# Gated cross attention and a routed feed-forward layer: routing work shared out otherwise between the shared expert's last 16 units, and the tile loop's entry reordered

## The chip, the cores and the metric

The kernel runs on one core of a Trainium2 chip. The metric is device time in microseconds (us). Three timed runs of the kernel before gave 618.29, 621.5 and 621.91 us, a median of 621.5 us.

## The reference

The input `x` is 4 batches of 512 tokens of width 512, the context 4 x 512 x 256. Two residual steps follow each other; all of it is float32.

```python
# step 1: attention among context positions, applied to the layer norm of x
query, key = ctx @ Wq.T + bq, ctx @ Wk.T + bk            # width 128
attention = softmax(query @ key.T)                         # 512 x 512 per batch
x = x + tanh(g_xattn) * einsum('bln,bmn->blm', layernorm(x), attention)
# step 2: a mixture of experts on the layer norm of the new x, 2048 tokens
scores = sigmoid(X @ gate_w.T)                             # 8 experts
_, idx = top_k(scores + router_bias, 2)
w = scores at idx, divided by their sum
out  = sum over the two experts of w * (silu(X @ W1[e]) * (X @ W3[e])) @ W2[e]   # 512 -> 352 -> 512
out += (silu(X @ sw1.T) * (X @ sw3.T)) @ sw2.T             # shared expert, hidden width 704
x = x + tanh(g_ffn) * out
```

## The kernel before, in words

Tokens are handled in tiles of 128. A float32 product is made of three passes with split operands (`product3`): the high part times high, high times low, low times high. The high part is a copy that ScalarE (ACT) makes, the low part a difference that VectorE (DVE) makes, so each operand of TensorE (PE) goes through both.

The program has three stages. In the first, attention of the four batches runs in an order written out by hand, and the shared expert's units for the first two batches are woven in. In the second ("the 16 units" here, `SOLO = 16`) the shared expert runs on the last two batches. The shared hidden width of 704 is cut in two halves of 352, and a unit is one tile of tokens with one half: units 0 to 7 are batch 2, units 8 to 15 batch 3. In the third stage (`routed`) the tokens are gathered by expert into tiles of 128 rows, here 37 tiles, each of which goes through its expert's up products, gate and down product; GpSimd (POOL) adds the result to the output with an indirect DMA and gathers the rows of a later tile with another.

A unit has these steps. PE: `last_up(i, 0)` (12 matmuls into `b_h1`), `turn_g(i - 1)` (transposes of the previous unit's `g`), `last_up(i, 1)` (12 matmuls into `b_h3`), `last_down(i - 1)` (9 matmuls). ACT: `hidden(i)` (the tanh, line 590), then `gT_hi(i - 1)`. DVE: one `shared_step(i)`, which is `half(i)` (line 770), `gT_lo(i - 1)` (lines 781 and 783), `shared_product(i)` (line 776) and `add_last(i - 2)` (line 790). `last_down(i - 1)` on PE waits for `gT_lo(i - 1)`, so for DVE to have come as far as `shared_step(i)`.

The routing of the tokens is computed while the 16 units run. It is a chain of small DVE operations: `top_two` picks experts from `score`, which ACT makes from the logits (`scores`); `mask` goes to PE, which counts with it (`rank`, after `last_up(6, 0)`); the counts give each expert's first tile (`first`, `begin`), each token's slot (`slot_f`, `row_of`, `tile_of`), and one-hot matrices (`rows_one_hot`, `tiles_one_hot`), which PE multiplies (`rows_of_tiles`, 16 matmuls, in units 11 and 14) into the list of rows of each tile; `tile_tab` is a table of where each tile's weights lie. DVE works in program order. The routing is cut into pieces, and each piece stands in DVE's stream between two `shared_step` calls. A piece here is named by the step that it follows.

The third stage is a loop on each engine whose bounds are partly read from memory: `n_used`, the number of tiles in use, is loaded into a register (`value_load`), as is the place of a tile's weights (`r`, `r0`). `s_yacc` counts the shared expert's sums that DVE has added; `YACC` is their full number, which the last `add_last` brings.

Of the kernel before, what the change touches and what calls it, by code (L numbers as in the profile page):

```python
# [11 lines left out]
TB = L // P  # L12
# [14 lines left out]
RT = 60  # L27
# [4 lines left out]
LT = 2 * TT // 4 * 4  # L32
# [45 lines left out]
YACC = Y0 + 1  # L78
# [8 lines left out]
def flamingo_kernel(nc, x, ctxT, wqk, bqk, rbias, gates, wall, out, xn_dram):  # L87
# [12 lines left out]
    with ExitStack() as es:  # L100
# [470 lines left out]
        def _(act):  # L571
# [20 lines left out]
            def gT_hi(u):  # L592
                act.wait_ge(s_gT_ps, u + 1)
                a.activation(gT_h[:, :, :].rearrange("p c n -> p (c n)")[:, 0:2 * P], b_gT[:, 0:2 * P], ACT.Copy)
                a.activation(gT_h[0:FCH[2], 2, :], b_gT[0:FCH[2], 2 * P:3 * P], ACT.Copy).then_inc(s_gT_h, 1)  # L595
# [102 lines left out]
            for q in range(1, SOLO):  # L698
                hidden(u0 + q)
                if q == 4:  # L700
                    scores(later)
                gT_hi(u0 + q - 1)

# [45 lines left out]
        def _(dve):  # L749
# [163 lines left out]
            shared_step(3)  # L913
            shared_step(4)
            dve.wait_ge(s_score, 3)
# [8 lines left out]
            v.tensor_tensor(mask[:, :].rearrange("p (t e) -> p t e", t=TT), one_hot[0][:, :, :], one_hot[1][:, :, :], ALU.add).then_inc(s_mask, 1)  # L924
            shared_step(5)

# [6 lines left out]
            link(v.tensor_scalar(weighted[:, :, :], weighted[:, :, :], tg[:, 1:2], None, ALU.mult), base)  # L933
            shared_step(6)

# [9 lines left out]
            total = incl[:, TT - 1:TT, :].rearrange("p o e -> p e o")  # L945
            shared_step(7)

# [20 lines left out]
            link(v.tensor_scalar(first_r[:, :], first[:, :], float(P), None, ALU.mult), base)  # L968

            link(v.tensor_tensor(cnt[:, :, :], incl[:, :, :], cnt[:, :, :], ALU.subtract), base)  # L970
            link(v.tensor_tensor(cnt[:, :, :], cnt[:, :, :], over(first_r[:, :], TT), ALU.add), base)
# [36 lines left out]
            shared_step(10)  # L1008
            shared_step(11)
            dve.wait_ge(s_tab_ps, 1)  # L1010
            rows_one_hot(1)

# [13 lines left out]
            link(v.tensor_tensor(stepped[:, :, :], passed[:, :, :], over(short[:, 0:E - 1], RC), ALU.mult), base)  # L1026
            link(v.tensor_reduce(begun, stepped[:, :, :], AX, ALU.add), base)
            shared_step(12)
            tiles_one_hot(1)

            v.tensor_scalar(tile_i[:, 0, :], expert, 2.0, None, ALU.add)
# [12 lines left out]

            shared_step(13)
            shared_step(14)
# [49 lines left out]
        def _(pe):  # L1096
# [166 lines left out]
            for i in range(1, SOLO):  # L1263
                last_up(i, 0)
                if i == 6:
                    rank()
                if i in (11, 14):
                    rows_of_tiles((i - 11) // 3)
                turn_g(u0 + i - 1)
                last_up(i, 1)  # L1270
                last_down(i - 1)
# [8 lines left out]
            pe.wait_ge(s_route, 1)  # L1280
            turn_x(0, 16)
            r = pe.value_load(tile_tab[0:1, IN_RING, 0:1], min_val=SLOT[0], max_val=SLOT[-1])
            xh, xl = (x[:, :, :].rearrange("p c n -> p (c n)") for x in (xT_h, xT_l))
# [7 lines left out]
            last_down(SOLO - 1)  # L1291
            pe.wait_ge(s_yacc, YACC)

            def routed(t, k, landed):
# [8 lines left out]
                up(1, r, xh, xl)  # L1303
                r0 = pe.value_load(tile_tab[0:1, IN_RING, bass.ds(t, 1)], min_val=SLOT[0], max_val=SLOT[-1])
                pe.wait_ge(s_ycp, t + 1)
                down(t + 2 * TT, r0, k % 2, True, True).then_inc(s_y, 1)

            n_used = pe.value_load(used[0:1, :], min_val=LT, max_val=RT)
            with pe.Fori(0, LT // 4) as j:
# [43 lines left out]
```

## Time and profile before

| What | us |
|---|---|
| median of three timed runs | 621.5 (618.29 to 621.91) |
| the profiled execution | 618.4 |
| its span in the profile | 616.6 |
| PE busy | 575.5 (93% of the span) |
| DVE busy | 308.9 (50%) |
| ACT busy | 233.3 (38%) |
| POOL busy | 177.2 (29%) |

The profile takes one execution apart. Its own time is 618.4 us, 1.8 us over the span, and 3.1 us under the median of the timed runs. The granted TensorE clock had a mean of 0.972. The time line of the span is 0 to 616.6 us: the 16 units lie between about 222 and 346 us, the loop over the routed tiles between 350 and 607 us. A row of the time line gives the start, the length, the engine, the line and the operation, and in brackets the idle time of the engine before it with what ended it.

### The profile page before, as it was taken

What the parts mean: (1) busy time and instruction counts of PE and PEld (TensorE: products, weight loads), DVE (VectorE), ACT (ScalarE), POOL (GpSimd) and SP (SyncE); (2) the same over time, 40 slices, a digit from 0 to 9 for tenths busy, and PEclk for the clock granted to TensorE, in tenths of its full rate; (3) what the DMA queues carried; (4) which work ended last, traced back from release to release, by engine and by line L of the source; (5) the groups of instructions that cost most, each with busy time, mean ns of one, the idle gap of its engine ahead of it and who ended that gap; (6) DMA issues with size and microseconds to landing.
All of it is one profiled execution on the core that took longest, in us unless ns stands there. A gap on an engine that the chain in (4) does not pass through costs nothing.

```text
span 616.6 us, 10967 instructions
## 1 busy us (share of the span) xinstructions
PE 575.5 (93%) x3250; PEld 521.2 (85%) x3251; DVE 308.9 (50%) x673; ACT 233.3 (38%) x471; POOL 177.2 (29%) x170
## 2 busy tenths in 40 slices
PE   6888999999999999998979799999999999999993
PEld 5677898889889899987868699988999898999992
DVE  2877754665443415579573244444444444444442
ACT  3776443536211311111101245444454444544542
POOL 2696400010030060000003034343434443344332
PEclk8799999999999969999989899999999999999997
DMA  8981200002031150002332445747444665434443
GB/s 308 408 295 68 90 15 1 1 35 92 12 137 44 54 195 2 1 0 88 129 146 67 144 110 95 204 84 214 77 92 87 196 159 137 88 68 72 93 76 52
DMA packets 21520, 65.31 MB, mean 106 GB/s; under 512 B 2672, under 2 KB 2928, under 8 KB 20592
## 3 DMA queue, kind: packets, MB, share of 16 engines
q0 software_dynamic: 10432, 27.46, 20.9%
q1 hardware_dynamic: 11056, 37.44, 16.5%
q8 instruction: 18, 0.29, 0.2%
q14 instruction: 14, 0.11, 0.1%
HBM read 46.28 MB, written 18.61 MB: 105 GB/s over the span
## 4 chain that ended last, share of the span: by engine, by line
PE 70%; DMA 10%; DVE 6%; POOL 5%; issue 4%; ACT 2%; SPq 0%; ACTq 0%; POOLq 0%; DVEq 0%
PE bank L1104 44%; PE bank L1136 19%; DMA out<-ysb,row_idx 5%; DMA xs<-xn_dram,row_idx 4%; PE bank L1126 3%; PE bank L1276 2%; PE bank L1111 2%; POOL ring_l L501 2%; POOL out L554 2%; DMA gate_in<-gates 1%; DVE acc L790 1%; DVE st L810 1%; PE bank L1258 1%; ACT ysb L732 1%; DVE tile_hot L996 0%
## 5 line engine op out<-in xcount | busy, mean ns | idle before, releaser
L554 POOL DMA_INDIRECT out<-ysb,row_idx x37 | 70.9, 1917 | 153.6 <-ACT ysb L732 131.3
L1104 PE MATMUL bank<-ring_h,xT_h 128*128 x304 | 102.8, 338 | 5.0 <-issue 3.5
L1104 PE MATMUL bank<-ring_l,xT_h 128*128 x304 | 99.0, 326 | 0.0
L1104 PE MATMUL bank<-ring_h,xT_l 128*128 x304 | 98.7, 325 | 0.0
L1136 PE MATMUL bank<-ring_h,gT_h 128*128 (+3 forms) x207 | 83.2, 402 | 9.2 <-DVE gT_l L783 9.2
L1104 PE MATMUL bank<-ring_h,xTs_h 128*128 128x352 f32 (+2 forms) x272 | 91.7, 337 | 0.0
L1104 PE MATMUL bank<-ring_h,xTs_l 128*128 128x352 f32 (+2 forms) x272 | 88.7, 326 | 0.0
L1104 PE MATMUL bank<-ring_l,xTs_h 128*128 128x352 f32 (+2 forms) x272 | 88.6, 326 | 0.0
L1136 PE MATMUL bank<-ring_l,gT_h 128*128 (+3 forms) x207 | 82.2, 397 | 0.0
L1136 PE MATMUL bank<-ring_h,gT_l 128*128 (+3 forms) x207 | 82.1, 397 | 0.0
L536 POOL DMA_INDIRECT xs<-xn_dram,row_idx x40 | 39.6, 991 | 112.1 <-DVEq L1054 100.2
L1082 DVE TENSOR_TENSOR ring_l<-raw_l,ring_h x37 | 48.2, 1303 | 41.0 <-ACT ring_h L729 39.5
L1104 PEld LDWEIGHTS bank<-ring_h,xT_h 128*128 128x128 f32 x304 | 57.6, 190 | 11.7 <-issue 11.7
L590 ACT ACTIVATE silu<-bank 128x352 f32<-128x352 f32 x32 | 14.9, 466 | 123.6 <-PE bank L1104 123.6
L781 DVE TENSOR_TENSOR gT_l<-bank,gT_h 128x256 fp32r<-128x256 f32 x69 | 29.1, 422 | 62.0 <-ACT gT_h L595 62.0
L1104 PEld LDWEIGHTS bank<-ring_l,xT_h 128*128 128x128 f32 x304 | 57.8, 190 | 0.1
L1104 PEld LDWEIGHTS bank<-ring_h,xT_l 128*128 128x128 f32 x304 | 57.7, 190 | 0.0
L712 ACT ACTIVATE xT_h<-bank 128x512 fp32r<-128x512 f32 x39 | 23.4, 600 | 82.4 <-PE bank L1104 76.7
L1104 PEld LDWEIGHTS bank<-ring_l,xTs_h 128*128 128x128 f32 x272 | 53.3, 196 | 1.2
L1104 PEld LDWEIGHTS bank<-ring_h,xTs_h 128*128 128x128 f32 x272 | 53.1, 195 | 1.2
L1136 PEld LDWEIGHTS bank<-ring_h,gT_h 128*128 128x128 f32 (+1 forms) x207 | 39.2, 190 | 17.2 <-issue 10.0
L1104 PEld LDWEIGHTS bank<-ring_h,xTs_l 128*128 128x128 f32 x272 | 53.0, 195 | 0.0
(187 smaller groups left out, 965.1 us busy)
## 6 DMA issues: line engine op xcount, KB each, us to landing
raw_l<-wall SPq DMA_DIRECT2D x7, 2196.0 KB, 8.3
raw_l<-wall SPq DMA_DIRECT2D x12, 549.0 KB, 9.6
ring_h<-wall POOLq DMA_DIRECT2D x12, 549.0 KB, 6.8
acc<-x SPq DMA_DIRECT2D x4, 1024.0 KB, 11.9
xn_dram<-rows SPq DMA_DIRECT2D x16, 256.0 KB, 2.0
out<-acc SPq DMA_DIRECT2D x4, 1024.0 KB, 5.3
ctx_f<-ctxT SPq DMA_DIRECT2D x4, 512.0 KB, 7.1
xs<-xn_dram,row_idx POOLq DMA_INDIRECT x40, 4.2
```

Of the source, the lines that this page charges most:

```text
L501: gp.tensor_tensor(ring_l[:, ring_part(i, IDLE)], raw_l[:, at:at + PART], f(ring_h[:, ring_part(i)]), ALU.subtract).then_inc(s_shared, 1)
L536: pool.indirect_dma_start(xs[:, t % 4, :], None, xn_dram, bass.IndirectOffsetOnAxis(row_idx[:, t:t + 1], 0)).then_inc(s_xs[t % 4], 16)
L554: pool.indirect_dma_start(out, bass.IndirectOffsetOnAxis(row_idx[:, t:t + 1], 0), ysb[:, t % 2, :], None, compute_op=ALU.add).then_inc(s_a ...
L590: a.activation(silu[:, :], b_h1[:, 0:F], ACT.Tanh, scale=0.5).then_inc(s_th, 1)
L712: a.activation(xT_h[:, :, :].rearrange("p c n -> p (c n)"), b_xT[:, :], ACT.Copy).then_inc(s_xT_h, 1)
L781: v.tensor_tensor(gT_l[:, :, :].rearrange("p c n -> p (c n)")[:, 0:2 * P], b_gT[:, 0:2 * P], f(gT_h[:, :, :].rearrange("p c n -> p (c n)") ...
L1082: v.tensor_tensor(ring_l[:, bass.ds(into, PW)], raw_l[:, bass.ds(at, PW)], f(ring_h[:, bass.ds(at, PW)]), ALU.subtract).then_inc(s_job, 1)
L1104: o = t_.matmul(out, s, m, start=(n == 0), stop=(n == 3 * len(pairs) - 1))
L1111: o = t_.transpose(dst[:, c * P:(c + 1) * P], src[:, c * P:(c + 1) * P], ident[:, :])
L1126: o = t_.transpose(b_gT[0:w, c * P:(c + 1) * P], g[:, c * P:c * P + w], ident[:, :])
L1136: o = t_.matmul(b_y[k][:, :], s, m, start=(start and n == 0), stop=(stop and n == last))
L1276: o = t_.transpose(b_xT[:, c * P:(c + 1) * P], xs[:, k, c * P:(c + 1) * P], ident[:, :])
```

## The change

DVE: `shared_step(4)` to `shared_step(7)` and `shared_step(11)`, `shared_step(13)` move later in the routing chain, so the piece boundaries change. Nothing is computed otherwise. ACT: the sigmoid of batch 2's logits comes one unit earlier and waits for DVE's `half` of unit 3. PE: `rank` runs in unit 5, not 6; `n_used` is loaded before the first routed tile; and the wait for `s_yacc` moves from before the loop to before the down product of each tile in the loop.

```diff
@@ ACT
             for q in range(1, SOLO):
                 hidden(u0 + q)
-                if q == 4:
+                gT_hi(u0 + q - 1)
+                if q == TB - 1:
+                    act.wait_ge(s_silu, u0 + TB + 1)
                     scores(later)
-                gT_hi(u0 + q - 1)
@@ DVE
             shared_step(3)
-            shared_step(4)
             dve.wait_ge(s_score, 3)
...
             v.tensor_tensor(mask[:, :].rearrange("p (t e) -> p t e", t=TT), one_hot[0][:, :, :], one_hot[1][:, :, :], ALU.add).then_inc(s_mask, 1)
-            shared_step(5)
+            shared_step(4)
...
             link(v.tensor_scalar(weighted[:, :, :], weighted[:, :, :], tg[:, 1:2], None, ALU.mult), base)
-            shared_step(6)
+            shared_step(5)
...
             total = incl[:, TT - 1:TT, :].rearrange("p o e -> p e o")
-            shared_step(7)
+            shared_step(6)
...
             link(v.tensor_scalar(first_r[:, :], first[:, :], float(P), None, ALU.mult), base)
+            shared_step(7)
             link(v.tensor_tensor(cnt[:, :, :], incl[:, :, :], cnt[:, :, :], ALU.subtract), base)
...
             tiles_one_hot(0)
             shared_step(10)
-            shared_step(11)
-            dve.wait_ge(s_tab_ps, 1)
-            rows_one_hot(1)
...
             link(v.tensor_reduce(begun, stepped[:, :, :], AX, ALU.add), base)
+            shared_step(11)
+            dve.wait_ge(s_tab_ps, 1)
+            rows_one_hot(1)
             shared_step(12)
             tiles_one_hot(1)
+            shared_step(13)
...
             dve.sem_inc(s_route, 1)
-            shared_step(13)
             shared_step(14)
@@ PE
-                if i == 6:
+                if i == 5:
                     rank()
...
             turn_x(0, 16)
+            n_used = pe.value_load(used[0:1, :], min_val=LT, max_val=RT)
             r = pe.value_load(tile_tab[0:1, IN_RING, 0:1], min_val=SLOT[0], max_val=SLOT[-1])
...
             last_down(SOLO - 1)
-            pe.wait_ge(s_yacc, YACC)
...
                 r0 = pe.value_load(tile_tab[0:1, IN_RING, bass.ds(t, 1)], min_val=SLOT[0], max_val=SLOT[-1])
+                pe.wait_ge(s_yacc, YACC)
                 pe.wait_ge(s_ycp, t + 1)
                 down(t + 2 * TT, r0, k % 2, True, True).then_inc(s_y, 1)
-            n_used = pe.value_load(used[0:1, :], min_val=LT, max_val=RT)
```

The order of the instructions shows what moves. On DVE, where the experts' first tiles (`first_r`) are ready and the tokens' slots (`cnt`) are begun, there stood before one unbroken run of operations:

```order
L967 TENSOR_SCALAR begin<-begin 128x7 [waits s_dve]
L968 TENSOR_SCALAR first_r<-first 128x8 [waits s_dve]
L970 TENSOR_TENSOR cnt<-pre_137,cnt 128x128 [waits s_dve]
L971 TENSOR_TENSOR cnt<-cnt,first_r 128x128 [waits s_dve]
L972 TENSOR_TENSOR cnt<-bank,cnt 128x128 [waits s_dve]
```

Now `shared_step(7)` (the rows on `silu`, `gT_l`, `g` and `acc`) stands between them:

```order
L967 TENSOR_SCALAR begin<-begin 128x7 [waits s_dve]
L968 TENSOR_SCALAR first_r<-first 128x8 [waits s_dve]
L771 SCALAR_TENSOR_TENSOR silu<-silu,bank 128x352 [waits s_th,s_dve]
L782 TENSOR_TENSOR gT_l<-bank,gT_h 128x256 [waits s_gT_h]
L784 TENSOR_TENSOR gT_l<-bank,gT_h 96x128
L777 SCALAR_TENSOR_TENSOR g<-silu,bank 128x352 [waits s_h3,s_silu]
L791 SCALAR_TENSOR_TENSOR acc<-bank,tg,acc 128x512 [waits s_y,s_yacc]
L971 TENSOR_TENSOR cnt<-pre_137,cnt 128x128
L972 TENSOR_TENSOR cnt<-cnt,first_r 128x128 [waits s_dve]
```

What was one piece of the routing is two. Further down on DVE, after `shared_step(11)`, the one-hot matrix of rows and the comparisons that make `passed` stood together before:

```order
L790 SCALAR_TENSOR_TENSOR acc<-bank,tg,acc 128x512 [waits s_y]
L985 TENSOR_TENSOR row_hot<-iota_c,row_of 128x2048 [waits s_tab_ps]
L1015 TENSOR_TENSOR passed<-iota_t,first 128x434
L1020 TENSOR_REDUCE tile_f<-passed 128x62 [waits s_dve]
L1015 TENSOR_TENSOR passed<-iota_t,begin 128x434 [waits s_dve]
```

Now the comparisons come a unit earlier, after `shared_step(10)`, and the one-hot matrix alone follows `shared_step(11)`:

```order
L1024 TENSOR_TENSOR stepped<-passed,short 128x434 [waits s_dve]
L1025 TENSOR_REDUCE tile_f<-stepped 128x62 [waits s_dve]
L771 SCALAR_TENSOR_TENSOR silu<-silu,bank 128x352 [waits s_th,s_dve]
L782 TENSOR_TENSOR gT_l<-bank,gT_h 128x256 [waits s_gT_h]
L784 TENSOR_TENSOR gT_l<-bank,gT_h 96x128
L777 SCALAR_TENSOR_TENSOR g<-silu,bank 128x352 [waits s_h3,s_silu]
L791 SCALAR_TENSOR_TENSOR acc<-bank,tg,acc 128x512 [waits s_y]
L986 TENSOR_TENSOR row_hot<-iota_c,row_of 128x2048 [waits s_tab_ps]
L771 SCALAR_TENSOR_TENSOR silu<-silu,bank 128x352 [waits s_th]
```

The wait for PE's first table product (`s_tab_ps`) stays with the one-hot matrix. On PE, at the entry of the tile loop, the last down product of the 16 units (line 1136) was followed by the load of `used` with the wait for the last sum:

```order
L1136 MATMUL bank<-ring_l,gT_h 128x512
L1136 MATMUL bank<-ring_h,gT_l 128x512
L1308 TENSOR_LOAD used [waits s_yacc]
L1308 ISA x2
L1309 UNCONDITIONAL_BRANCH
L1309 ISA
L1296 TENSOR_LOAD tile_tab
L1296 ISA x2
L1297 REGISTER_ALU
L1298 REGISTER_ALU [waits s_xT_l]
L1104 ISA [waits s_job,s_silu]
```

Now the down product (line 1137 of the changed file) is followed by the jump into the loop at once, and the load of `used` stands before the first routed tile:

```order
L1137 MATMUL bank<-ring_l,gT_h 128x512
L1137 MATMUL bank<-ring_h,gT_l 128x512
L1310 UNCONDITIONAL_BRANCH
L1310 ISA
L1297 TENSOR_LOAD tile_tab
L1297 ISA x2
L1298 REGISTER_ALU
L1299 REGISTER_ALU [waits s_xT_l]
L1105 ISA [waits s_job,s_silu]
```

Between them and the first up product of the loop no wait on `s_yacc` is left; it stands with the waits ahead of each tile's down product.

## Rows read from the trace of the kernel before

**Rows 1.** Waits of PE, whole span: waiter, what it waited for; us, times, longest.
```profile
PE bank L1136 <- DVE gT_l L783: 9.2, 5, 3.5
PE bank L1276 <- DMA xs<-xn_dram,row_idx: 4.1, 4, 1.3
PE bank L1104 <- issue: 3.5, 1, 3.5
```

**Rows 2.** Time line of ACT, the tanh of units 8 to 14: start us, length us.
```profile
274.45 0.46 ACT L590 ACTIVATE silu<-bank 128x352 f32<-128x352 f32 x1 [5.38 <-PE bank L1104]
...
284.49 0.47 ACT L590 ACTIVATE silu<-bank 128x352 f32<-128x352 f32 x1 [9.14 <-PE bank L1104]
...
290.79 0.47 ACT L590 ACTIVATE silu<-bank 128x352 f32<-128x352 f32 x1 [5.41 <-PE bank L1104]
...
298.08 0.47 ACT L590 ACTIVATE silu<-bank 128x352 f32<-128x352 f32 x1 [6.39 <-PE bank L1104]
...
306.12 0.47 ACT L590 ACTIVATE silu<-bank 128x352 f32<-128x352 f32 x1 [5.40 <-PE bank L1104]
...
314.98 0.46 ACT L590 ACTIVATE silu<-bank 128x352 f32<-128x352 f32 x1 [7.96 <-PE bank L1104]
...
325.25 0.46 ACT L590 ACTIVATE silu<-bank 128x352 f32<-128x352 f32 x1 [9.38 <-PE bank L1104]
```

**Rows 3.** Time line of DVE, units 7 to 13: pieces of the routing.
```profile
271.59 0.28 DVE L949 TENSOR_TENSOR tmp<-pre,iota_k 128x128 f32<-128x128 f32 x1
...
275.69 0.17 DVE L968 TENSOR_SCALAR first_r<-first 128x8 f32<-128x8 f32 x1
...
278.77 0.17 DVE L981 CAST tile_of<-slot_q 128x32 f32<-128x32 int32 x1
...
281.04 0.28 DVE L1001 TENSOR_TENSOR tmp<-one_hot,weighted 128x128 f32<-128x128 f32 x1
...
282.76 2.29 DVE L985 TENSOR_TENSOR row_hot<-iota_c,row_of 128x2048 fp32r<-128x2048 f32 x1
...
287.92 1.18 DVE L994 TENSOR_TENSOR tile_hot<-iota_t,tile_of 128x992 fp32r<-128x992 f32 x1
...
291.46 1.19 DVE L998 TENSOR_TENSOR tile_hot<-tile_hot,token 128x992 fp32r<-128x992 f32 x1
...
305.48 0.60 DVE L1015 TENSOR_TENSOR passed<-iota_t,first 128x434 f32<-128x434 f32 x1
...
308.84 0.60 DVE L1027 TENSOR_REDUCE tile_f<-stepped 128x62 f32<-128x434 f32 x1
...
311.54 1.18 DVE L994 TENSOR_TENSOR tile_hot<-iota_t,tile_of 128x992 fp32r<-128x992 f32 x1
...
317.97 0.15 DVE L1042 TENSOR_TENSOR used<-ntile,first 128x1 int32<-128x1 f32 x1
```

**Rows 4.** Chain of waits, 335 to 375 us: start us, us, what.
```profile
347.38 2.63 issue
350.01 3.74 PE bank L1104 x12
...
361.33 1.94 PE bank L1104 x12
363.27 2.10 PE bank L1136 x9
```

**Rows 5.** Busy time in a stretch: PE, PEld, DVE, ACT, POOL, granted clock, DMA, GB/s.
```profile
351.00:353.00 2.00, 2.00 (x8) 2.00 (x8) 0.00 (x0) 0.00 (x0) 0.00 (x0) 0.50 1.14 348
```

**Rows 6.** PE's sequencer by line: ns min/median/max, first and last start us.
```profile
L1308 PEldq TENSOR_LOAD <-used x1: 317/317/317, 347.4 to 347.4; - x1
```

**Rows 7.** PE's sequencer, the loop's first load of a weight place.
```profile
L1296 PEldq TENSOR_LOAD <-tile_tab x1: 916/916/916, 348.3 to 348.3; - x1
```

**Rows 8.** The same load two tiles later.
```profile
L1296 PEldq TENSOR_LOAD <-tile_tab x1: 364/364/364, 363.1 to 363.1; - x1
```

**Rows 9.** PE's sequencer, a wait of its own in the loop, whole span.
```profile
L1299 PEldq EVENT_SEMAPHORE  x37: 51/51/51, 349.8 to 598.8; - x37
```

## The prediction

> **What bounds the kernel now.** I began with what PE waits for, since PE is busy in nearly the whole span: a time that no wait of PE's shows is hardly to be had. [rows 1] is the whole list of its larger waits outside attention. The largest, 9.2 us in 5 waits, is `last_down` waiting for DVE's `gT_lo`. The next, 4.1 us in 4 waits, is the gather of a tile's rows in the routed loop. The third, 3.5 us in a single wait, is "issue", idle time that no semaphore explains. The first and the third are what the change touches.
>
> Next I read the time line of ACT, because its tanh marks the beat of the 16 units: it runs as soon as PE has finished `last_up(i, 0)` [rows 2]. The undisturbed beat is 290.79 - 284.49 = 6.30 us. The other distances are 10.04 (units 8 to 9), 7.29 (10 to 11), 8.04 (11 to 12), 8.86 (12 to 13) and 10.27 us (13 to 14). The 8.04 contains the 16 matmuls of `rows_of_tiles`, which the change leaves as they are. So four beats are too long for no work of PE's: by 3.74, 0.99, 2.56 and 3.97 us, 11.26 us together. That is more than the waits alone, since PE also runs slowly after a long one.
>
> The time line of DVE shows why [rows 3]. The piece after `shared_step(7)` runs from 271.59 to 278.94 without a break, 7.35 us, and `gT_lo(7)`, which PE wants for `last_down(7)`, stands behind it. I compare each piece with the beat that it disturbs:
> - after step 8, 281.04 to 285.05 (row_hot ends it): 4.01 us, beat 9 to 10 is 6.30, cost 0
> - after step 9, 287.92 to 292.65: 4.73 us, cost 0.99
> - after step 7: 7.35 us, cost 3.74
> - after step 11, 6.2 us (a row_hot of 2.29 and 305.48 to 309.44, less some overlap): cost 2.56
> - after step 12, 311.54 to 318.12: 6.58 us, cost 3.97
>
> The rule that I read out of these is: DVE has about 3.6 to 4.0 us a unit that PE doesn't notice; beyond that PE loses the piece's length less 3.6. The last one costs 1 us more than the rule says.
>
> For the 3.5 us of issue I followed the chain of waits at the entry of the routed loop [rows 4]. The last sum of the shared expert ends at 347.38, and PE starts 2.63 us later, at 350.01. Within these stand the load of `used`, 0.32 us [rows 6], and the loop's first load of a weight place, 0.92 us [rows 7], where one in full run takes 0.36 [rows 8]. After the gap the up product takes 3.74 us in place of 1.94 [rows 4]: the granted clock from 351 to 353 us is 0.50, 1.2 GHz in place of 2.4 [rows 5].
>
> **The change, part by part.**
>
> *Pieces up to step 5.* They are the old ones, each a unit earlier, and none of their beats was long. ACT's sigmoid now waits for `half(3)`, but has nothing to do until the next tanh. Cost 0; without that cover it would be the sigmoid alone, well under 1 us. `rank` moves by a unit, its `mask` with it: 0.
>
> *The piece of 7.35 us is cut.* After step 6 stands 271.59 to 275.86, 4.27 us; after step 7 the rest to 278.94, 3.1 us. The second costs nothing. The first is between the free 4.01 and the rule's 0.67; I take 0.3, nearer the row at 4.01. It replaces 3.74, so -3.4 us (bounds -3.1 and -3.7).
>
> *After steps 8 and 9*: unchanged, 0 and 0.99 us stay.
>
> *After step 10*, where nothing stood, now the 3.96 us that make `passed` (305.48 to 309.44). That is under 4.01, and in unit 11 PE is held up by `rows_of_tiles` for 8.04 - 6.30 = 1.74 us more, which is room for DVE. Cost 0. After step 11 stays the row_hot alone, 2.29 us: cost 0 in place of 2.56.
>
> *After step 12* stay the four operations of `tile_hot`. They are as long as those after step 9, 4.73 us, so 0.99 us in place of 3.97: -3.0 us. The table's small operations, 1.9 us, go behind step 13, where unit 14 has the 1.74 us of room again: 0.
>
> The 16 units: -3.4 - 2.6 - 3.0 = -9.0 us. For a beat that keeps its cost I allow 0.5 us each way, so -8.0 to -9.9.
>
> *The entry of the loop.* The wait for the last sum no longer stands ahead of the load, the jump and the first up product. What is left between the last down product and the up product (jump, load of the weight place, three waits) took, behind the load of `used`, from about 348.1 to 350.0, 1.9 us. Does it lie under the down product? [rows 8] and [rows 4] say yes: in full run the load starts at 363.1, when the down product that PE does before it (363.27 to 365.37) has not begun. PE's sequencer is a whole down product, 2.1 us, ahead, and 1.9 fits. What the up product reads, `xT_l` of the next tile, is made during the down product as in every tile. So the 3.5 us go, and with them the half clock, 3.74 - 1.94 = 1.8 us: -5.3 us. Bounds: the sequencer is not ahead, the 1.9 us follow the down product and only 3.5 - 1.9 = 1.6 us go (and the clock may fall as before); or all of 5.3. I take 5.3, since the row of the same load in full run is the nearer one.
>
> The Trainium skill, Advanced Engine Details and Errata, "Sequencer Loop", says that engine instructions are put in a queue, where they wait, while the sequencer goes on to control instructions. By it the sum is the same -5.3, and the trace's 363.1 against 363.27 agrees. The same page's "ISA Cache" speaks against the change: instructions come in few large cache lines, so a jump to a new place can have to wait for them. By it the 0.92 us of the first load would stay where the code is entered, but the sum changes only if that outlasts the down product.
>
> *The load of `used`* now stands ahead of the first routed tile, behind the transposes of its rows, whose split by ACT and DVE PE has to await anyway. 0; uncovered 0.3 us.
>
> *The new wait in the loop*, 37 times, has long been met: PE's idle time of 3.5 us [rows 1] ended at 350.01, so the last shared down product ended at 346.5, and the last sum came 0.9 us behind it; the first new wait stands behind two up products, 2 x 1.94 = 3.9 us at the least. It has its price in the sequencer, 51 ns each [rows 9], 1.9 us if nothing covers it. The sequencer is ahead, as above, so I take 0.
>
> *What is late next.* The store of the last batch and a load of the next expert's weights (both issued after the last sum) used to run partly in PE's gap. Now the first addition and gather of the loop come 5.3 us nearer to them. A gather delayed by a transfer costs what the 4 in [rows 1] do: 1.0 us on average, 1.3 at most. I take 0.3, bounds 0 and 1.3.
>
> **Sum.** -9.0 - 5.3 + 0.3 = -14.0 us. The profiled execution took 618.4 us, so 604.4. That execution is 3.1 us under the median of 621.5, and beside the lowest timed run; a median may fall on either level. I put the prediction between, at 606 us.
>
> **Rivals.**
> - *The entry stays exposed.* The sequencer runs ahead only where the loop is in full run, and at the jump code has to be fetched. For it: the 0.92 us in [rows 7]; against: [rows 8]. Gain 9.0 + 1.6 - 0.3 = 10.3, so 608 us by the profiled execution, 611 by the median. Chance 0.16. What the Trainium skill, Advanced Engine Details and Errata, "ISA Cache", says of code that has to be fetched would lead here.
> - *The cut pieces cost more than the rule says.* If 3.6 us is the limit everywhere, the pieces of 4.27, 4.01 and 3.96 us cost 0.4 more each, and if the two of 4.73 cost 1 us above the rule, as the last row does, it is 3.2 us together: 608 us by the profiled execution, 611 by the median. For it: 3.97 where the rule has 3.0; against: 4.01 cost nothing. Chance 0.10.
> - *The loop gives back.* With its start moved against the weight transfers, there is a longer gather wait behind each transfer, or the first addition is late: +1.3 us once to 4 x 1.3 = 5.2, so 606 to 610 us, 3 more by the median. For it: gathers have no slack beside transfers [rows 1]; against: later loads are issued by counts of finished tiles and keep their place. Chance 0.08.
> - *Slower: the wait in the loop is paid in full.* Its place is before each tile's down product. If it holds PE's sequencer so that the next tile's loads no longer run ahead, each tile pays up to the 0.36 of a load plus 0.15 for the waits, 37 x 0.51 = 19 us, less the 14.0: 623 us on the profiled scale. It decides from 14.0 / 37 = 0.38 us a tile on. Against: 51 ns is a seventh of that, and two such waits stand there already. Chance 0.02.
> - *No more than a percent of gain*, from two of the above at once (11 us lost): chance 0.04, 613 to 618 us.
>
> The forecast itself: 0.60.
>
> **Range and chances.** The forecast reaches from 602 (all bounds at their best, 618.4 - 15.2 = 603.2, less a little for spread) to 609. Adding the exposed entry on the median's scale and a late gather takes it to 613. Leaving out what lies beyond, 602 to 613 us holds about 0.85. Below 1% (6.2 us) this kernel's measurement can't tell a change from none. Faster by more: all cases but the last two, 0.94; within 1%: 0.04; slower: 0.02.
>
> **What would show it.** In the profile after: tanh distances of 6.3 to 6.7 at units 8 to 9 and 12 to 13, 7.3 at 10 to 11 and 13 to 14, 8.0 twice where `rows_of_tiles` stands. PE's waits for `gT_lo` down from 9.2 to about 2 us in all. No wait of 3.5 us by issue, no row at 0.50 behind the last shared down product, and the first up product of the loop at 1.9 us. Still 4 or 5 waits for gathers. It is wrong if a piece under 4 us stalls PE, if the first up product of the loop starts 1 us or more after the down product, or if a routed tile's up and down products stand further apart than [rows 4] have them.

## The result and the profile after

Four timed runs of the changed kernel gave 599.88, 605.65, 606.26 and 608.23 us, a median of 605.95 us; the kernel before, run beside it, had a median of 621.25 us (618.29 to 621.91). The ratio is 0.976, with a 95% interval of 0.972 to 0.980. The change makes the kernel 2.4% faster. The profiled execution took 606.3 us, with a span of 604.5 us; before it was 618.4 and 616.6 us. So the spans differ by 12.1 us, the medians by 15.3 us: the profiled run of before was a low one.

The waits of PE in the changed kernel, as in [rows 1] (waiter, what it waited for; us, times, longest):

```profile
PE bank L1105 <- DVE qk_l L827: 3.9, 1, 3.9
PE bank L1277 <- DMA xs<-xn_dram,row_idx: 3.8, 4, 1.3
...
PE bank L1137 <- DVE gT_l L784: 2.1, 4, 0.8
PE bank L1105 <- DVE xT_l L1061: 2.0, 2, 1.5
```

The wait for `gT_lo` fell from 9.2 to 2.1 us, the wait of 3.5 us by issue is gone, the gather waits are as before. The wait for `qk_l` (2.1 us before) lies in attention, in code that the change does not touch. One line is new in part: of the 2.0 us for `xT_l`, 1.5 us is the wait at the first transposed tile, and 0.5 us falls inside the loop's entry, to which I come back.

ACT's tanh, as in [rows 2], from unit 7 (start us, length us; in brackets the idle time before it):

```profile
269.39 0.46 ACT L590 ACTIVATE silu<-bank 128x352 f32<-128x352 f32 x1 [5.39 <-PE bank L1105]
276.32 0.47 ACT L590 ACTIVATE silu<-bank 128x352 f32<-128x352 f32 x1 [6.04 <-PE bank L1105]
282.62 0.47 ACT L590 ACTIVATE silu<-bank 128x352 f32<-128x352 f32 x1 [5.41 <-PE bank L1105]
289.19 0.46 ACT L590 ACTIVATE silu<-bank 128x352 f32<-128x352 f32 x1 [5.67 <-PE bank L1105]
296.20 0.46 ACT L590 ACTIVATE silu<-bank 128x352 f32<-128x352 f32 x1 [6.11 <-PE bank L1105]
304.25 0.47 ACT L590 ACTIVATE silu<-bank 128x352 f32<-128x352 f32 x1 [5.41 <-PE bank L1105]
310.53 0.46 ACT L590 ACTIVATE silu<-bank 128x352 f32<-128x352 f32 x1 [5.39 <-PE bank L1105]
317.81 0.46 ACT L590 ACTIVATE silu<-bank 128x352 f32<-128x352 f32 x1 [6.38 <-PE bank L1105]
```

The seven beats from unit 7 to unit 14 are 6.93, 6.30, 6.57, 7.01, 8.05, 6.28 and 7.28 us, together 48.42. Before they were 6.28, 10.04, 6.30, 7.29, 8.04, 8.86 and 10.27, together 57.08. The units gave 8.66 us.

The chain of waits at the entry of the tile loop, as in [rows 4] (start us, us, what):

```profile
337.01 2.09 PE bank L1137 x9
339.10 1.92 PE bank L1105 x12
...
341.79 1.93 PE bank L1105 x12
343.71 2.10 PE bank L1137 x9
345.81 0.46 issue
346.28 2.18 PE bank L1105 x12
```

The last shared down product ends at 339.10, and the loop's first up product starts in the same instant. It takes 1.92 us; in [rows 4] it was 3.74. But the second up product of the loop starts 0.46 us late and takes 2.18. The busy time in stretches shows that the half clock of [rows 5] is gone (PE, PEld, DVE, ACT, POOL, granted clock, DMA share, GB/s):

```profile
340.00:342.00 2.00, 2.00 (x17) 1.98 (x16) 0.01 (x1) 0.90 (x3) 0.00 (x0) 1.00 0.54 205
342.00:344.00 2.00, 2.00 (x13) 1.93 (x12) 0.86 (x3) 0.00 (x0) 0.00 (x0) 1.00 1.01 288
344.00:346.00 2.00, 1.81 (x8) 1.13 (x6) 0.96 (x2) 1.54 (x2) 0.00 (x0) 1.00 1.11 357
```

So the span's difference divides as follows:

| Stretch (from ACT's tanh starts) | before | after | change |
|---|---|---|---|
| start of the span to unit 1 (untouched code) | 230.16 | 231.38 | +1.22 |
| units 1 to 7 | 38.01 | 38.01 | 0 |
| units 7 to 14 | 57.08 | 48.42 | -8.66 |
| units 14 to 15 | 8.05 | 8.05 | 0 |
| unit 15 to the loop's first tile (8.47 + 12.01 before) | 20.48 | 15.20 | -5.28 |
| the loop's first tile to its second | 6.82 | 7.43 | +0.61 |
| the rest of the loop | 256.00 | 256.01 | 0 |

The sum is -12.11 us. The first row is not the change's: in the runs below, whose code is the same up to there, it lies between 228.53 and 233.7.

### The profile page after: what moved, and what is told of

The parts are those of the page before. It is cut to its first block, busy times and chain, and to the rows that moved or that the text cites. A ratio compares the mean times of both kernels' runs of the same rounds, so it can differ in the third digit from the quotient of the medians.

```text
span 604.5 us, 10978 instructions
## 1 busy us (share of the span) xinstructions
PE 573.1 (95%) x3250; PEld 519.2 (86%) x3251; DVE 308.8 (51%) x673; ACT 233.5 (39%) x471; POOL 177.4 (29%) x170
## 4 chain that ended last, share of the span: by engine, by line
PE 74%; DMA 11%; POOL 5%; DVE 4%; issue 4%; ACT 1%; SPq 0%; ACTq 0%; POOLq 0%; DVEq 0%
PE bank L1105 45%; PE bank L1137 20%; DMA out<-ysb,row_idx 5%; DMA xs<-xn_dram,row_idx 4%; PE bank L1127 3%; PE bank L1112 3%; PE bank L1277 2%; POOL ring_l L501 2%; POOL out L554 2%; DMA gate_in<-gates 1%; DVE st L811 1%; PE bank L1259 1%; ACT ysb L733 1%; DVE tile_hot L997 0%; DVE tile_hot L999 0%
```

## The experiments

The theory after the result was: the two parts work independently, the units by the length of the routing pieces, the entry by the sequencer's run ahead under the last down product. The rivals were the prediction's. The kernels of each group ran beside the kernel before on one chip.

### The change again, and each part alone

`after_again` is the changed kernel without an edit.

> The changed kernel once more, as the base for the others of this call. If the 12.1 us between the two profiles hold and the 3 us on top in the timed medians are the level on which the profiled run of before happened to lie, this is 12 to 15 us under before. If the 1.2 us by which its 16 units began later are the change's doing, they begin late here too (tanh of unit 1 at 231.4 in place of 230.2); if they are the runs' own spread, this profile or before's has another value.

`pieces_only` has the new division of the routing, and the old entry:

```diff
@@ PE, against the changed kernel
-            n_used = pe.value_load(used[0:1, :], min_val=LT, max_val=RT)
...
             last_down(SOLO - 1)
+            pe.wait_ge(s_yacc, YACC)
...
-                pe.wait_ge(s_yacc, YACC)
...
+            n_used = pe.value_load(used[0:1, :], min_val=LT, max_val=RT)
```

> The new division of the routing, ACT's sigmoid and rank as changed, but the loop's entry as before (load of used and wait for the last sum ahead of the loop). Theory of two separate gains: the stretch from the tanh of unit 7 to that of unit 14 is 48.4 us as in the changed kernel (57.1 before), and PE is idle 3.5 us at the entry at the old price of 5.3 us, so 8.7 us faster than before. Rival (the gains hang together, the shorter units hide part of the entry or a gather gives them back): less than 7 or more than 10.

`entry_only` has the old division, and the new entry:

```diff
@@ against the changed kernel: DVE (likewise shared_step 4 to 7 and 13)
             shared_step(10)
+            shared_step(11)
+            dve.wait_ge(s_tab_ps, 1)
+            rows_one_hot(1)
...
-            shared_step(11)
-            dve.wait_ge(s_tab_ps, 1)
-            rows_one_hot(1)
@@ PE (on ACT the sigmoid likewise goes back)
-                if i == 5:
+                if i == 6:
                     rank()
```

> The old division of the routing, only the entry of the loop changed. Theory: 5.3 us less between unit 15's tanh and that of the loop's first tile (15.2 in place of 20.5), 0.6 us back at the next tile, where ACT's register loads take 0.85 and 1.36 us beside the store of the last batch; 4.7 us faster in all, the units' stretch at 57.1. Rival (exposed entry): 1.6 us.

Measured, with a median of 619.79 us (618.21 to 621.03) for before:

| Kernel | median us | ratio, 95% interval | against before |
|---|---|---|---|
| after_again | 607.30 (606.17 to 607.44) | 0.979 (0.977 to 0.982) | -12.5 |
| pieces_only | 611.24 (610.64 to 612.75) | 0.987 (0.984 to 0.990) | -8.6 |
| entry_only | 615.74 (615.42 to 616.03) | 0.993 (0.991 to 0.996) | -4.1 |

The parts add up within the spread of the runs: 8.6 + 4.1 = 12.7 against 12.5 together. The chain of waits of `pieces_only` has the old stall at the entry back, at about the old price (the loop's first tile comes 12.10 us after its predecessor, 12.01 before, and the second after 7.57, 6.82 before):

```profile
340.16 2.55 issue
342.71 3.88 PE bank L1105 x12
```

and the granted clock fell again (columns as above):

```profile
343.00:345.00 2.00, 2.00 (x8) 2.00 (x8) 0.00 (x0) 0.00 (x0) 0.00 (x0) 0.50 1.25 313
```

In `entry_only` the tanh of unit 15 and that of the loop's first tile are 5.3 us closer, as in the changed kernel. The second tile gives back 0.4 us (7.22 against 6.82), and the profiled run reached unit 1 2.1 us later than that of before (232.3 against 230.16), so its span is only 2.7 us shorter; the medians differ by 4.1. In the units PE waits less for `gT_lo` than in [rows 1]:

```profile
PE bank L1136 <- DVE gT_l L783: 7.9, 5, 3.5
```

and yet the seven beats take 57.15 us, as long as before. They are divided otherwise. On ACT's time line:

```profile
276.55 0.46 ACT L590 ACTIVATE silu<-bank 128x352 f32<-128x352 f32 x1 [5.38 <-PE bank L1104]
288.16 0.47 ACT L590 ACTIVATE silu<-bank 128x352 f32<-128x352 f32 x1 [10.71 <-PE bank L1104]
...
320.03 0.46 ACT L590 ACTIVATE silu<-bank 128x352 f32<-128x352 f32 x1 [9.34 <-PE bank L1104]
327.42 0.46 ACT L590 ACTIVATE silu<-bank 128x352 f32<-128x352 f32 x1 [6.49 <-PE bank L1104]
```

The three long beats are 11.61, 10.24 and 7.39 us; before, with the same pieces, they were 10.04, 8.86 and 10.27. The stretches behind the 7.35 us piece show why (columns as above), first in `entry_only`:

```profile
280.00:282.00 2.00, 0.00 (x0) 0.00 (x0) 1.86 (x9) 0.00 (x0) 0.00 (x0) 1.00 0.00 0
...
284.00:286.00 2.00, 2.00 (x6) 1.63 (x6) 1.86 (x5) 0.00 (x0) 0.00 (x0) 0.50 0.00 0
```

then in the kernel before, and there also behind the piece after step 12:

```profile
278.00:280.00 2.00, 0.00 (x0) 0.00 (x0) 1.86 (x10) 0.00 (x0) 0.00 (x0) 1.00 0.00 0
...
282.00:284.00 2.00, 2.00 (x14) 1.91 (x13) 1.90 (x4) 0.00 (x0) 0.00 (x0) 1.00 0.03 8
...
320.00:322.00 2.00, 2.00 (x6) 1.59 (x5) 0.40 (x1) 0.00 (x0) 0.00 (x0) 0.50 0.00 0
```

PE stands still for the same 3.5 us behind the first of these pieces. In `entry_only` the clock then falls to 0.50, in the kernel before it stays at 1.00 there and falls behind the last piece instead. The chain of waits gives the price: behind the first piece the down product and the up product after it take 3.36 and 2.47 us in `entry_only`, 2.34 and 1.94 in the kernel before. That is 1.55 us, and the beats differ by 1.57. Over the three beats the same piece costs from 1.4 to 2.9 us more in one kernel than in the other. The sums of the three differ by 0.07 us; that they came out nearly equal is seen here once, and no more is claimed.

### One cut without the other

`first_cut` keeps the cut of the 7.35 us piece and puts the pieces after steps 11 and 12 back as in `entry_only`.

> The changed kernel, with steps 11 and 13 back in their old places: only the piece of 7.35 us is cut (and all before it moved up a unit). Theory by the lengths: beats of 6.9 (units 7 to 8), 6.3, 6.6, 7.0 and 8.0 as in the changed kernel, but 8.9 (12 to 13) and 10.3 (13 to 14) as before, so 5.6 us slower than the changed kernel: the cut is worth 3.1, the move of steps 11 and 13 is worth 5.6. Rival (delays pass on from unit to unit): the late beats shorten with the early ones.

One run gave 612.7 us, beside 620.3 for before; the span was 610.9 us. ACT's time line:

```profile
305.63 0.47 ACT L590 ACTIVATE silu<-bank 128x352 f32<-128x352 f32 x1 [5.41 <-PE bank L1105]
314.48 0.46 ACT L590 ACTIVATE silu<-bank 128x352 f32<-128x352 f32 x1 [7.95 <-PE bank L1105]
324.67 0.46 ACT L590 ACTIVATE silu<-bank 128x352 f32<-128x352 f32 x1 [9.29 <-PE bank L1105]
```

The beats after units 12 and 13 are 8.85 and 10.19 us, as before the change (8.86 and 10.27), the five ahead of them those of the changed kernel. The seven take 53.91 us. So the first cut is worth 57.08 - 53.91 = 3.17 us, the second and third 53.91 - 48.42 = 5.49 us. Each piece acts on its own beat.

### The pieces evened out

If the length of a piece is what counts, the two pieces of 4.73 us, the 4.27 and the 4.01 still have something to give. `balanced` moves the sums of the weights (1.7 us) up to step 4, the count of tiles (0.9 us) up to step 5, and the comparison that begins each `tile_hot` (1.2 us) to right behind `row_hot`:

```diff
@@ DVE, against the changed kernel
             (end of the piece after shared_step(4))
+            for k in range(2):
+                link(v.tensor_tensor(tmp[:, :, :], one_hot[k][:, :, :], weighted[:, :, :], ALU.mult), base)
+                link(v.tensor_reduce(wk[:, k, :], tmp[:, :, :], AX, ALU.add), base)
+            (wk_h and wk_l, made from wk)
             shared_step(5)
...
-            shared_step(6)
             (three operations that end in ntile)
+            shared_step(6)
...
-            (the same sums, wk_h and wk_l)
             rows_one_hot(0)
+            tiles_equal(0)
...
             rows_one_hot(1)
+            tiles_equal(1)
```

> The changed kernel with its pieces evened out further: the sums of the weights (1.7 us) go to the piece after step 4, the count of tiles (0.9) to the one after step 5, and the first operation of each tile_hot (1.2) moves up behind its row_hot. Pieces are then 3.8, 2.9, 3.4, 3.1, 3.5, 3.6, 4.0, 3.5, 3.6, 1.9 us after steps 4 to 13. Theory (PE stalls only beyond about 3.8 us): the stalls of 0.63, 0.27, 0.71 and 0.98 us at units 8, 10, 11 and 14 go, tanh of unit 7 to unit 14 takes 45.8 in place of 48.4, 2.6 us faster than the changed kernel. Rival (the stall at 4 us comes from something else than the length, as the port or the clock): no more than 1 us.

The median is 602.29 us (599.32 to 603.24), the ratio to before 0.970 (0.966 to 0.974): 5.0 us under `after_again` in the same call. The seven beats are 6.27, 6.30, 6.41, 6.30, 8.04, 6.29 and 6.27, together 45.88, 2.54 us less than in the changed kernel. PE's wait for `gT_lo` is all but gone:

```profile
PE bank L1141 <- DVE gT_l L784: 0.4, 1, 0.4
```

What is left of it, 0.1 us of a beat, belongs to the piece after step 8, which takes 3.4 us; the two of 3.5 us after steps 9 and 12 cost nothing. The spans of the two profiled runs, 605.5 and 601.4, differ by 4.1 us: 2.6 are the beats and 0.8 the start, with unit 1 at 230.5 against 231.3 us. Of the other 0.7 us, 0.5 stands in PE's waits for gathers (4.7 us in 4 waits in `after_again`, 4.2 in 4 here). The 0.9 us by which the medians stand further apart I can't place.

### The entry: what lies under the down product

`wait_moved` puts the load of `used` back where it was, behind the last down product, but leaves the wait for the last sum in the loop:

```diff
@@ PE
-            n_used = pe.value_load(used[0:1, :], min_val=LT, max_val=RT)
...
+            n_used = pe.value_load(used[0:1, :], min_val=LT, max_val=RT)
```

> The changed kernel with the load of used back at the loop, but without the wait for the last sum ahead of it. Theory (the sequencer runs a down product, 2.1 us, ahead): load 0.7 and entry 1.9 make 2.6, so PE is idle for 0 to 0.5 us and nearly the whole 5.3 us stay. Rival (the load is what costs): 0.7 us or more slower.

One run gave 607.2 us, its beats are those of the changed kernel. The load, by PE's sequencer, and the chain of waits:

```profile
L1309 PEldq TENSOR_LOAD <-used x1: 315/315/315, 336.9 to 336.9; - x1
```

```profile
337.83 2.09 PE bank L1137 x9
339.92 1.93 PE bank L1105 x12
```

The load of 0.32 us is issued before the down product starts, and the up product follows the down product at once. With the wait moved, the whole gain of the entry is there, and moving the load of `used` as well adds nothing. The Trainium skill, Advanced Engine Details and Errata, "Sequencer Loop", has the sequencer go on to control instructions while the engine's work waits in a queue; this row agrees, for a jump into a loop too.

`load_early` is the opposite: the load of `used` early, the wait for the sum still ahead of the loop.

```diff
@@ PE
             last_down(SOLO - 1)
+            pe.wait_ge(s_yacc, YACC)
...
                 r0 = pe.value_load(tile_tab[0:1, IN_RING, bass.ds(t, 1)], min_val=SLOT[0], max_val=SLOT[-1])
-                pe.wait_ge(s_yacc, YACC)
```

> The changed kernel with used loaded early, but the wait for the last sum ahead of the loop as before. Theory (the wait is what keeps the sequencer from running ahead): PE idle about 2.8 us (3.5 less the load's 0.7), with the half clock behind it, so 4 to 4.6 us slower than the changed kernel. Rival (the load is what costs): under 1 us slower.

The chain of waits, and the clock beside it:

```profile
337.12 1.36 issue
338.48 2.19 PE bank L1105 x12
```

```profile
337.00:341.00 4.00, 2.52 (x17) 2.52 (x18) 0.10 (x1) 0.29 (x1) 0.00 (x0) 1.00 0.74 238
```

PE idles from 336.26 to 338.48, 2.2 us, and the clock stays at 1.00. The first two tiles come 9.21 and 6.74 us after their predecessors, against 6.72 and 7.43 in the changed kernel: 1.8 us more. The half clock that I had expected with it did not come. The run as a whole took 605.0 us, less than the changed kernel, because it reached unit 1 at 228.5 us, 2.9 earlier. With the wait still in place, then, the early load does pay: over the two tiles `pieces_only` needs 12.10 + 7.57 = 19.67 us, `load_early` 15.95. The load of `used` is out of the stall, and the load of the weight place behind it, at 337.4, takes 0.32 us where it takes 0.87 in `pieces_only`. So the old entry's 5.3 us are 2.2 us of idle time that the wait makes by itself, 1.3 us that it makes together with the two loads behind it, and 1.8 us of the clock, which fell to 0.50 behind the longer stall in `pieces_only` as in [rows 4, 5]. Each of these kernels was profiled once.

### Does a wait in the loop cost anything?

`more_waits` adds eight waits that are always met ahead of each tile's down product:

```diff
@@ PE
+                for _ in range(4):
+                    pe.wait_ge(s_yacc, YACC)
+                    pe.wait_ge(s_ycp, t + 1)
                 pe.wait_ge(s_yacc, YACC)
```

> The changed kernel with the two met waits ahead of each tile's down product five times over: eight more waits a tile, 51 ns each if they take the sequencer's time, 0.41 us a tile and 15 us over 37 tiles. Theory (the sequencer is far enough ahead): the tile's period stays at 6.72 to 6.75 us and nothing changes. Rival (the wait in the loop has a price): up to 0.41 us a tile, 15 us.

One run gave 605.7 us. On ACT's time line the first operation of the routed tiles (line 709):

```profile
354.06 0.47 ACT L709 ACTIVATE silu<-bank 128x352 f32<-128x352 f32 x1 [0.94 <-PE bank L1105]
360.79 0.47 ACT L709 ACTIVATE silu<-bank 128x352 f32<-128x352 f32 x1 [0.94 <-PE bank L1105]
```

The distance of 6.73 us is that of the kernel without them, though each takes 51 ns as in [rows 9]: eight are 0.41 us a tile, 15 us over 37 tiles, all hidden. That takes away the price of the slower rival, whose bound was 0.51 us a tile: nine waits fit where it doubted one.

### The late second tile, and slow register loads

The 0.46 us of issue at 345.81 in the changed kernel are new. ACT's `xT_hi` of the next tile started at 344.46, 0.75 us after the up product's end at 343.71. Ahead of it on ACT stand two loads of registers from the table in the core's memory. The sequencers' rows (ns min/median/max, first and last start us), PE's three first, ACT's two behind:

```profile
L1297 PEldq TENSOR_LOAD <-tile_tab x1: 316/316/316, 336.4 to 336.4; - x1
...
L1305 PEldq TENSOR_LOAD <-tile_tab x1: 879/879/879, 341.1 to 341.1; - x1
...
L1297 PEldq TENSOR_LOAD <-tile_tab x1: 917/917/917, 343.5 to 343.5; - x1
...
L724 ACTq TENSOR_LOAD <-tile_tab x1: 852/852/852, 341.5 to 341.5; - x1
...
L725 ACTq TENSOR_LOAD <-tile_tab x1: 1359/1359/1359, 342.7 to 342.7; - x1
```

Over the whole loop the medians of the same four loads are 317 and 303 ns on PE, 280 and 278 on ACT (single ones of PE's are slow later too, 0.69 us at 357.8). This is the 0.92 us of [rows 7] again, which I had taken for the jump into new code. It isn't: the first row is PE's load right behind the jump, and it takes 0.32 us. PE's slow loads come inside tiles that run already, and ACT has them too. Beside it SP issued two transfers (start us, us, what):

```profile
339.99 0.40 SPq L362 DMA_DIRECT2D out<-acc  x1
340.48 0.45 SPq L414 DMA_DIRECT2D raw_l<-wall  x1
```

The store of the last batch, 1 MB, landed 5.1 us after its issue, the 2.2 MB of weights after 11.6. The store's packets (2 KB each) are recorded from 340.9 to 344.7, the first of the weights' at 344.2, so the slow loads lie among the store's. In the kernel before the store was issued at 347.39, its packets begin at 348.3, and the slow load stood at 348.3. Two experiments part the transfers. `weights_later` holds the weights back by two tiles:

```diff
@@ SP
             store_x2(B - 1, YACC)
-            sp.wait_ge(s_y, Y0)
+            sp.wait_ge(s_y, Y0 + 2)
```

> The changed kernel, the transfer of the fourth expert's weights (2.2 MB) held back by two tiles, so that the store of the last batch (1 MB, read from SBUF) runs alone at the entry. In the changed kernel register loads take 0.85 to 1.36 us from 341 to 344.4, beside both, and 0.28 to 0.32 elsewhere. Theory (it is the store): they are as slow here, and the loop's second tile starts 0.5 us late as before. Rival (the two together, or the weights): 0.3 us and no late start. By the reading that it is the jump into the loop that costs: PE's load of 0.92 is as long.

`store_behind` issues the weights first:

```diff
@@ SP
-            store_x2(B - 1, YACC)
             sp.wait_ge(s_y, Y0)
             sp.wait_ge(s_raw, 32)
             load_raw(3)
+            store_x2(B - 1, YACC)
```

> The changed kernel, the store of the last batch issued behind the transfer of the fourth expert's weights. Theory (it is the store): the register loads at the entry take 0.3 us beside the weights, and are slow where the store runs, some 6 to 8 us later; the loop's first addition, which waits for the store, is 4 to 6 us late and a gather wait of PE's of 2 to 5 us follows. Rival (any saturated transfer, or the jump): slow at the entry all the same.

In `weights_later` the store is alone, its packets recorded from 341.1 to 344.0. ACT's loads there and behind it:

```profile
L724 ACTq TENSOR_LOAD <-tile_tab x2: 278/576/874, 341.7 to 348.4; - x2
```

The first takes 874 ns, the second, 6.7 us later, 278; on line 725 it is 667 at 342.9, where the changed kernel has 1359. So the loads are slow beside the store alone. The longest is longer with the weights issued right behind the store: 1.29 to 1.38 us in the seven profiles that have it there, 0.67 in this one. The second tile is no longer late: its distance is 6.74 us. In `store_behind` the transfer issued first is that of the weights:

```profile
L724 ACTq TENSOR_LOAD <-tile_tab x2: 277/282/286, 342.1 to 348.9; - x2
```

Both are fast, and the second tile comes after 6.74 us here too. The weights ahead of the store, at a DMA share of 0.99 from 342 to 343 us, do not slow these loads. The slow ones come later: one of PE's takes 620 ns at 344.2, and DVE's two, at 345.3 and 346.9, take 1214 and 980 ns, where they take 331 and 320 in the changed kernel, at 345.2 and 346.0, beside the weights alone (DVE's first, over the whole loop):

```profile
L1080 DVEq TENSOR_LOAD <-tile_tab x37: 301/306/1214, 345.3 to 599.3; - x37
```

This does not fit a store that slows loads by its own packets. They are recorded from 347.6 to 351.8, behind all three, and the three loads of PE and ACT from 348.4 to 349.5, in their midst, take 309, 277 and 278 ns. So the two experiments show that the slow loads go with the store and move when it moves, and that neither the jump nor the weights alone bring them. What in the store does it, they do not show. A later load of 824 ns at 356.2, when the store has landed, fits neither; beside it the loop's first indirect addition runs. That one stays open too.

Neither is a gain. In `weights_later` (one run, 606.9 us) PE waits for five gathers, 4.5 us together, in place of 3.8. In `store_behind` (one run, 612.9 us) the store landed only at about 352, the loop's first addition had to wait for it, and the gather behind the addition came late:

```profile
PE bank L1277 <- DMA xs<-xn_dram,row_idx: 8.4, 5, 4.7
```

With the wait of 4.7 us one tile takes 13.7 us for 6.7: the clock is 0.50 from 361 to 363 us, and the up product behind the wait takes 3.5 us for 1.9. Of the late start's 0.6 us nothing was to be won that way.

### The best of both

`balanced_store` is `balanced` with the last batch's store in two halves, the first as soon as two of its tiles are done (POOL waits for one store more):

```diff
@@ SP
-            store_x2(B - 1, YACC)
+            store_tiles(B - 1, 0, 2, YACC - 2)
+            store_tiles(B - 1, 2, 4, YACC)
@@ POOL
-            pool.wait_ge(s_out, 16 * B)
+            pool.wait_ge(s_out, 16 * (B + 1))
```

> The evened-out pieces, and the last batch stored in two halves, the first after the sum of unit 13, the second (0.5 MB) after the last sum. Theory: the stretch at the entry in which register loads are slow is halved, ACT's two loads come to 0.6 to 1.4 in place of 2.2 us, the late start of 0.5 us at the loop's second tile goes, so 0.5 us faster than the evened-out pieces alone. Rival (the weights' transfer slows them): no difference.

ACT's time line at the entry (line 715 of this kernel):

```profile
334.12 0.47 ACT L715 ACTIVATE silu<-bank 128x352 f32<-128x352 f32 x1 [1.80 <-PE bank L1115]
...
340.83 0.47 ACT L715 ACTIVATE silu<-bank 128x352 f32<-128x352 f32 x1 [3.41 <-PE bank L1115]
...
347.55 0.47 ACT L715 ACTIVATE silu<-bank 128x352 f32<-128x352 f32 x1 [0.94 <-PE bank L1115]
```

The late start is gone: 6.72 us to the second tile, against 7.30 in `balanced` and 7.43 in the changed kernel. The median is 602.79 us (599.61 to 605.44), with a ratio to before of 0.971 (0.968 to 0.975). That can't be told from `balanced`, whose ratio is 0.970 (0.966 to 0.974). The 0.6 us is seen in one trace and lost in the spread of the start: this profiled run reached unit 1 at 233.7 us, 3.2 later than that of `balanced`.

## Why the prediction was right

The forecast was 606 us with 602 to 613; the median was 605.95. Its case, both stalls gone with no new one of size, is what happened. That the number is off by less than 0.1 us is luck; the case and its terms are not, as the list shows. Against the profiled execution, -14.0 us stood forecast and -12.1 came; 1.2 of the missing 1.9 us is the start of the run, which has nothing to do with the change.

- *Pieces up to step 5, 0.* Units 1 to 7 take 38.01 us in both.
- *The cut of the 7.35 us piece, -3.4.* By `first_cut` -3.17. The piece of 4.27 us cost 6.93 - 6.30 = 0.63 us, not 0.3. The rule had said 0.67; I leaned on the piece of 4.01 us that had cost nothing, and that was the worse guide. The cost also falls a beat earlier than I had put it, between units 7 and 8: the piece after a step delays the unit after next.
- *After steps 8 and 9, 0 and 0.99.* They cost 0.27 and 0.71. The piece of 4.01 us was free before, and is not now, though it is the same piece. DVE was done with it 0.5 us after the tanh of unit 9 before (284.99 against 284.49), and is now 1.07 us after it (283.69 against 282.62): behind the stalled unit DVE had come to it earlier within PE's beat. A price of zero read from a row behind a stall is a price with the stall's slack in it.
- *After steps 10, 11 and 13.* (`shared_step(13)` moves forward, ahead of the table's small operations, not later as the section on the change has it; the sum had it right.) The beats are 8.05, 6.28 and 8.05 us, as long as without a piece: 0, as forecast. Step 11's -2.6 came as 8.86 - 6.28 = -2.58.
- *After step 12, -3.0.* 10.27 - 7.28 = -2.99. The 1 us that the old row of 3.97 had over the rule goes with the clock: it was 0.50 from 320 to 322 us, and the down product behind the piece took 3.84 us, where the one behind the piece of 7.35 us took 2.34. In `entry_only` the same piece of 6.58 us costs 7.39 - 6.30 = 1.09, and the others cost more instead. The rule of 3.6 us holds to 0.4 us for every piece of 4.0 to 4.73 us in the changed kernel; for a piece over 6 us it is right only where the clock stays at 1.00.
- *The units together, -9.0 (-8.0 to -9.9).* Measured -8.66.
- *The entry, -5.3.* Measured -5.28, and the mechanism by each of its parts: the up product starts with the down product's end, the clock stays, and by `wait_moved` even the load of `used` fits under the down product. The rival of an exposed entry (0.16) did not happen. Its evidence, the 0.92 us of [rows 7], was real, but it was not the jump's: the changed kernel's load right behind the jump takes 0.32 us. The Trainium skill, Advanced Engine Details and Errata, "ISA Cache", gives the size and the number of the cache lines; that the jump would have to wait for one was my own step from there, and no run here shows such a wait.
- *The load of `used`, 0, and 37 waits, 0.* Both right; `more_waits` shows room for eight more.
- *A late gather, +0.3.* The gathers wait 3.8 us in 4 waits, for 4.1 in 4 in [rows 1]: no such thing. In `after_again`, the same kernel, it is 4.7 in 4, so one profile can't show a term of 0.3. What came late was the second tile, by 0.61 us, through register loads on ACT. The sum was nearly right by a mechanism that I had not named, and that is luck; of the two transfers I had seen the collision, and looked for it at the gather and not at the sequencers.
- *The level.* Against the lowest run I had 604.4 and went to 606 for the median. Unit 1 is reached between 228.5 and 233.7 us in kernels that are alike up to there, and that spread of 5 us is as large as the scatter of the timed runs. So 606 was a choice between two levels, and its exactness says nothing for the reading.

What stays open is what in the store slows the register loads, the load of 824 ns in `store_behind`, the 0.9 us of `balanced`'s median, and what makes the start vary. Of the last, one thing is on record: the five profiles with a granted clock of 1.00 from 40 to 60 us reach unit 1 at 228.5 to 231.6 us, the eight with 0.83 to 0.91 there at 231.3 to 233.7.

## What to carry to other kernels

Where small work is laid in pieces between the steps of a pipeline, compare each piece with the beat that it falls on, and even the pieces out: here what was up to 3.5 us cost at most 0.1 beside a unit of 6.3, 4.27 cost 0.63, 7.35 cost 3.7 and more. A wait at a loop's entry costs its own length and everything that the sequencer would otherwise have done under the last product, and if the clock falls behind it, half as much again (here 1.8 us on 3.5); move it to the first instruction that needs it, since waits that are met can be hidden under a busy engine (here nine or ten a tile were). Before taking a slow instruction at a jump for the jump's price, look for the same instruction elsewhere and for a transfer beside it.

## What the runs showed of the hardware

- A register load from the core's memory takes 0.28 to 0.32 us in the median on PE and ACT. In a stretch of 2 to 3.5 us that goes with a 1 MB store from that memory it takes 0.55 to 1.38 us. Beside 2.2 MB of weights alone it stayed at 0.28 on ACT (`store_behind`, at 342) and 0.32 to 0.33 on DVE (changed kernel). With the store queued behind the weights the slow stretch (0.62 us on PE, 1.21 and 0.98 on DVE) came ahead of the store's recorded packets, and loads among these took 0.28 to 0.31; the cause in the store is open.
- An idle time of 2.2 us at the loop's entry left the clock at 1.00; 3.4 to 3.5 us there were followed by 0.50 in two kernels, and an up product of 3.7 to 3.9 us for 1.9. In the units the same 3.5 us were followed by 0.50 in one kernel and by 1.00 in another. The price of a single stall is good to 1.5 us or worse.
- The same code takes between 228.5 and 233.7 us to the second of the 16 units (unit 1). Most of the difference is there early: the shared expert's first tanh comes at 58.3 to 61.9 us.
